# One half of a swapped key goes from ScalarE to VectorE, in two heads of each group

### What is the reference?

```python
q = (h @ wq + bq).reshape(b, s, H, HD).transpose(0, 2, 1, 3)
k = (h @ wk + bk).reshape(b, s, H, HD).transpose(0, 2, 1, 3)
...
q = q * cos + _rotate_half(q) * sin
k = k * cos + _rotate_half(k) * sin
scores = jnp.einsum('bhqd,bhkd->bhqk', q, k) / math.sqrt(HD)
...
probs = jax.nn.softmax(scores.astype(jnp.float32), axis=-1).astype(q.dtype)
out = jnp.einsum('bhqk,bhkd->bhqd', probs, v)
```

### What was edited?

In heads 3 and 4 of each group, 32 in all, ScalarE copies only one half of the key; VectorE copies the other, after it has multiplied the query by the cosines and before it adds the query's sines. A semaphore of its own tells GpSimd that VectorE's half is there.

```diff
             def sines(n, a):
                 pool.wait_ge(s_sh, 2 * n + a + 1)
+                if a == 1 and n % GH >= 2:
+                    pool.wait_ge(s_half_sh, n // GH * 2 + n % GH - 1)
                 tt(sh[:, a, :], sh[:, a, :], rope[:, 1, :], ALU.mult).then_inc(s_rs, 1)
...
-                A(sh[0:64, a, :], ps[64:128, bank, :], ACT.Identity, bias=bias[64:128, :])
-                A(sh[64:128, a, :], ps[0:64, bank, :], ACT.Identity, bias=bias[0:64, :]).then_inc(s_sh, 1)
+                ins = A(sh[0:64, a, :], ps[64:128, bank, :], ACT.Identity, bias=bias[64:128, :])
+                if a == 0 or hh < 2:
+                    ins = A(sh[64:128, a, :], ps[0:64, bank, :], ACT.Identity, bias=bias[0:64, :])
+                ins.then_inc(s_sh, 1)
...
-            def rotate(G, g, hh, a):
+            def cosines(G, g, hh, a):
                 n = 4 * G + hh
-                bank = PJ + 2 * (hh % 2) + a
                 c0 = COL[("bq", "bk")[a]] + 4 * g + hh
                 dve.wait_ge(s_sh, 2 * n + a + 1)
-                v.scalar_tensor_tensor(rc[:, a, :], ps[:, bank, :], vec[:, c0:c0 + 1], rope[:, 0, :], ALU.add, ALU.mult)
-                v.drain()
+                v.scalar_tensor_tensor(rc[:, a, :], ps[:, PJ + 2 * (hh % 2) + a, :], vec[:, c0:c0 + 1], rope[:, 0, :],
+                                       ALU.add, ALU.mult)
+                v.drain()
+
+            def rotated(G, hh, a):
+                n = 4 * G + hh
                 dve.wait_ge(s_rs, 2 * n + a + 1)
                 v.tensor_tensor(qk[:, hh % 2, a, :], rc[:, a, :], sh[:, a, :], ALU.add).then_inc(s_rope, 1)
+
+            def rotate(G, g, hh, a):
+                cosines(G, g, hh, a)
+                rotated(G, hh, a)
+
+            def half_swapped(G, g, hh):
+                c0 = COL["bk"] + 4 * g + hh
+                dve.wait_ge(s_QK, 8 * G + 8 + 2 * hh + 2)
+                v.tensor_scalar(sh[64:128, 1, :], ps[0:64, PJ + 2 * (hh % 2) + 1, :], vec[0:64, c0:c0 + 1], None,
+                                ALU.add).then_inc(s_half_sh, 1)
...
                         if 1 <= hh < 3:
-                            rotate(G, g, hh + 1, 0)
+                            cosines(G, g, hh + 1, 0)
+                            half_swapped(G, g, hh + 1)
+                            rotated(G, hh + 1, 0)
                             rotate(G, g, hh + 1, 1)
```

More of the change, by code:

```diff
@@ L289, in decoder @@
         s_sh = sem("sh")
+        s_half_sh = sem("half_sh")
         s_rs = sem("rs")
```

### What did one profiled run look like?

How to read it: one execution, slowest core, us unless ns; L and a number is a source line. 1 busy time by engine, 2 the same in 40 slices (tenths; PEclk the granted TensorE clock), 3 DMA queues, 4 the chain that set the end, 5 groups by cost and what they waited for, 6 DMA issues and landing times.

```text
span 2044.0 us, 22151 instructions
## 1 busy us (share of the span) xinstructions
PE 1810.9 (89%) x7392; PEld 1300.7 (64%) x7392; DVE 1277.2 (62%) x2631; ACT 1058.8 (52%) x2190; POOL 682.2 (33%) x469
## 2 busy tenths in 40 slices
PE   8797888888879688999989888999989999999797
PEld 3343466666555566777755776777747877777576
DVE  4777487877775567777765667777765553343412
ACT  6786366657662445666642445666622254444221
POOL 2465345645542334234231223323402221212122
PEclk9898989999898899999999999999989999999899
DMA  6324554343442752332441433233243433332340
GB/s 243 124 93 155 206 196 149 124 170 120 183 185 85 257 201 103 139 144 89 169 201 66 186 141 144 98 139 139 89 200 123 170 120 143 124 124 83 124 146 40
DMA packets 36977, 293.05 MB, mean 143 GB/s; under 512 B 4464, under 2 KB 4848, under 8 KB 19968
## 3 DMA queue, kind: packets, MB, share of 16 engines
q1 hardware_dynamic: 36576, 290.55, 38.1%
q10 hardware_dynamic: 288, 1.10, 0.1%
HBM read 217.19 MB, written 74.45 MB: 143 GB/s over the span
## 4 chain that ended last, share of the span: by engine, by line
PE 52%; ACT 14%; DVE 14%; DVEq 6%; POOL 5%; DMA 4%; issue 4%; ACTq 1%; SPq 0%; POOLq 0%
PE ps L1256 10%; PE ps L1258 10%; PE ps L1257 10%; PE ps L1329 7%; PE ps L1297 5%; PE ps L1248 3%; PE ps L1237 3%; DVE wkv L962 2%; DVE qk L865 2%; ACT signs L655 2%; ACT sh L677 2%; ACT sh L678 2%; DMA ws<-in_wset 1%; ACT PrPT L686 1%; DMA qk<-in_W 1%
## 5 line engine op out<-in xcount | busy, mean ns | idle before, releaser
L1256 PE MATMUL ps<-xh,w 128*128 128x512 f32 x768 | 303.9, 396 | 5.6 <-ACT rc L793 2.7
L1258 PE MATMUL ps<-xh,w 128*128 128x512 f32 x768 | 299.9, 390 | 0.0
L1257 PE MATMUL ps<-xl,w 128*128 128x512 f32 x768 | 299.8, 390 | 0.0
L655 ACT ACTIVATE signs<-tk,cand,sgn 128x512 bf16<-128x512 f32 x248 | 199.7, 806 | 176.4 <-DVE cand L911 165.4
L496 POOL TENSOR_TENSOR sh<-sh,rope 128x512 f32<-128x512 f32 x128 | 172.6, 1350 | 352.0 <-ACT sh L678 351.4
L1329 PE MATMUL ps<-PrPT,Vg 128*128 128x512 f32 (+3 forms) x512 | 169.7, 478 | 73.2 <-ACT PrPT L690 71.7
L1256 PE MATMUL ps<-w,oh 128*128 128x512 f32 x448 | 184.7, 412 | 4.2 <-POOL ol L515 4.2
L871 DVE TENSOR_REDUCE nmax<-ps 128x1 f32<-128x128 f32 (+3 forms) x256 | 115.4, 486 | 103.7 <-PE ps L1299 98.7
L1329 PEld LDWEIGHTS ps<-PrPT,Vg 128*128 128x128 f32 x512 | 89.7, 207 | 141.6 <-issue 105.0
L510 POOL TENSOR_TENSOR ol<-of,oh 128x512 fp32r<-128x512 f32 x64 | 82.5, 1289 | 285.6 <-ACT oh L702 285.4
L1257 PE MATMUL ps<-w,oh 128*128 128x512 f32 x448 | 177.7, 397 | 0.0
(11 more groups left out here) (183 smaller groups left out, 3737.3 us busy)
## 6 DMA issues: line engine op xcount, KB each, us to landing
w<-w_scratch SPq DMA_DIRECT2D x72, 2048.0 KB, 7.9
w_scratch<-w SPq DMA_DIRECT2D x24, 2048.0 KB, 10.3
ws<-in_wset SPq DMA_DIRECT2D x48, 512.0 KB, 5.5
kvr_scratch<-h SPq DMA_DIRECT2D x48, 256.0 KB, 2.0
wkv<-kvr_scratch SPq DMA_DIRECT2D x16, 768.0 KB, 4.2
qk<-in_W SPq DMA_DIRECT2D x4, 1024.0 KB, 9.1
sim_scratch<-simst SPq DMA_DIRECT2D x4, 1024.0 KB, 4.9
wkv<-in_x SPq DMA_DIRECT2D x4, 1024.0 KB, 5.1
```

What stands on the lines that cost most here:

```text
L655: ins = A(signs[:, t - STRUCK, :], tk[:, t, :], ACT.Sign, bias=cand[:, t:t + 1].bitcast(F32), scale=sgn[:, t:t + 1], accum_out=cnt[:, t:t ...
L1256: mm(dst, ah, bh, start=start, stop=False, skip_group_check=True)
L1257: mm(dst, ah, bl, start=False, stop=False, skip_group_check=True)
L1258: ins = mm(dst, al, bh, start=False, stop=stop, skip_group_check=True)
```

### How long did it take before?

| | value |
|---|---|
| time, median of 3 runs | 2048.25 us (2046.26 to 2049.39) |
| the profiled execution | 2046.14 us, span 2044.0 us |
| TensorE matmuls busy | 1810.9 us (89%) |
| VectorE busy | 1277.2 us (62%) |
| ScalarE busy | 1058.8 us (52%) |
| GpSimd busy | 682.2 us (33%) |
| mean granted TensorE clock | 0.953 |
| chain that ended last, by engine | TensorE 52%, ScalarE 14%, VectorE 14% |
| the half copies into `sh`, L677 | 128 in all, 87.7 us, 685 ns each |
| `weigh_values` (L1329) idle before it, put down to ScalarE's L690 | 71.7 us, 49 times |
| `h` (L1102), idle of VectorE before it, put down to TensorE | 90.9 us, 16 times |
| `scores` (L1297), idle before it, put down to VectorE | 0.8 us, once |

### What did the forecast say?

TensorE was taken to bound the attention, its matmuls busy 89% of the span. The sum 20 x 0.68 + 12 x 0.15 = 15 us (8 us if GpSimd is first), taken as 13 us, gave 2035 us, between 2026 and 2043.

### Faster or slower?

The edit saved 0.54% of the run time.

The changed kernel takes 2036.81 us (median of 6 runs, 2033.06 to 2037.34); the kernel before, run beside it, takes 2047.37 us (6 runs, 2045.20 to 2049.39). The ratio is 0.9946, 95% interval 0.9933 to 0.9959: 10.6 us faster. The profiled execution has a span of 2035.0 us against 2044.0 us.

A forecast was written before the change was run, and what follows sets the result against it.

The forecast's parts named there:

- a sum of 15 us: Gain over the changed heads if VectorE is first: 20 x 0.68 + 12 x 0.15 = 15 us.
- heads where VectorE comes late: Some heads where VectorE comes late from its search lose a little; forecast taken as 13 us.
- the sum's term for batch one: Batch one's changed heads, by the sum: 4 x 0.68 + 4 x 0.15 = 3.3 us gained.
- The step at TensorE's wait: Before the weighing of the values: idle time falls from 1.08 us to about 0.4 us, at most 0.68 us a head.
- The number of heads: Relief counted in 32 heads: at most 32 x 0.68 = 22 us.
- The race for the key's rotation: Query's addition against GpSimd's key sines: VectorE first keeps 0.68 us a head, sum 15 us; GpSimd first 0.3 us, sum 8 us.
- The third heads of batches two and three: Among 12 third heads where the key's addition meets GpSimd's product again: 0.15 us each.
- The way to the other side: VectorE's half late or slowed, plus blocked addition: scores 0.9 us later in half the heads, 14 us more, 2062 us; slower 0.06.

### Why was the prediction right, and where it was not?

Measured were 10.6 us, 2036.81 us against 2035 predicted. The forecast was a gain of 13 us, a sum of 15 us less 2 us for heads where VectorE comes late. The direction came out and the size nearly; the sum's term for batch one had the wrong sign.

**The main cause.** The kernel is faster because ScalarE makes one half less of the next head's key ahead of the copy of the transposed probabilities that TensorE waits for. In a head of the last batch TensorE's idle time before the weighing of the values fell from 1.08 us to 0.39 us, and that batch's sixteen heads from 252.3 us to 246.8 us, 0.68 us for each of its eight changed heads. With the half taken from ScalarE and given to nobody, the kernel took 15.4 us less; with VectorE making it, 10.6 us less.

**The step at TensorE's wait** (idle time near 0.4 us, at most 0.68 us for a head): right, 0.39 us.

**The number of heads** (32, each with 1.08 us of idle time to shorten): 29. Ahead of the third head in the first group of batches one to three TensorE had waited 0.11, 0.00 and 0.00 us. The sum gave these three heads 0.15 us each, so that the slip cost it 0.5 us.

**The race for the key's rotation** (if VectorE is first with the query's addition, the whole gain stays in undisturbed heads; if GpSimd is first, 0.3 us): VectorE was first in all 32 heads. It was no open race: GpSimd's sines of the key wait for VectorE's half, and VectorE adds the query right behind that half, 0.11 us before the sines start. The addition took 0.69 us in each head and the sines 1.71 us instead of 1.27 us. In the 17 undisturbed heads the rotation ended 1.89 us after the weighing's start, ahead of the scores at 2.23 us, and the whole gain stayed. The other outcome was seen in batch one with the half left out altogether, so that GpSimd waited for nobody: the query's addition took 1.80 us and a fourth head kept 0.3 us, as reckoned.

**The third heads of batches two and three** (0.15 us each, since the key's addition meets GpSimd's product again): right in kind and size, in six of the eight. Scores that had started 2.42 us after the weighing started 2.99 us after it, which leaves 0.69 - 0.57 = 0.12 us. With GpSimd's products moved elsewhere in both kernels the change was worth 17.5 us instead of 10.6 us, and 4.9 and 4.4 us in these two batches instead of 2.7 and 3.4 us. With ScalarE making both halves in these heads the two batches took the same time within 0.3 us.

**The term that was mis-sized: batch one.** "Some heads where VectorE comes late from its search lose a little", 2 us in all below the sum. By the sum batch one was to give 4 x 0.68 + 4 x 0.15 = 3.3 us; it lost 1.4 us, 4.7 us less than the sum had. The 2 us were an allowance, worked out from nothing, and it is by that allowance that the forecast lies as near as it does. In batch one VectorE does a step of the threshold search in front of the rotation, and in the third head of the second group it made its half 0.78 us after ScalarE's; the key's addition then ended 3.71 us after the weighing's start instead of 2.36 us, and TensorE waited 1.37 us. Over the four third heads of the batch these waits came to 3.8 us, against 0.8 us before. With ScalarE making both halves in the third heads of the first three batches they were 0.1 us, the kernel took 2033.1 us, 3 to 4 us less than the change, and by the profiled pair all of it came from batch one (304.2 us against 307.8 us).

**The way to the other side** named VectorE's half made late, or slowed by ScalarE reading the same bank. Late it was: in six heads of batch one, in five by 0.78 us and in one by 2.9 us, and that is the term above (in two heads of the next batches it came 2.45 us late, and TensorE waited for neither). Slowed it wasn't: 743 to 746 ns in all 32 heads, and 743 to 745 ns with the half moved behind the query's addition, where ScalarE had left the bank. The Trainium skill's page "PSUM — Partial Sum Buffer", section "PSUM bank collisions raise a hardware error", says that two engines may be in one bank at once if they are in different quarters of the partitions; here ScalarE read partitions 64 to 127 and VectorE 0 to 63, and these durations show no wait.

**Left open.** By batch the attention gave -1.4 + 2.7 + 3.4 + 5.4 = 10.1 us in the profiled pair; the rest of the span grew by 1.1 us. It grew in every variant, by 0.5 to 2.6 us, mainly between the batches, where nothing was changed. What does it was not traced. Nor is it known how much of batch one's 1.4 us is scatter: in that batch stretches from head to head where nothing was changed also differ between profiles by up to 1 us. Three profiles bear on it (304.2 and 304.4 us without VectorE's half in its third heads, 307.8 us with it), and so do the waits, but the intervals of the ratios of the timed pair just overlap (0.9918 to 0.9945 and 0.9933 to 0.9959).

### What carries over to other kernels?

Work taken from an engine that another waits for is worth its duration only until the next wait that ends last: read the slack of that one too, head by head, before summing. Where the engine that takes the work has other duties in some stages, price each stage by itself: here one edit brought 5.4 us in the batch with idle helpers and lost 1.4 us in the busiest, and leaving 12 of its 32 places out made the kernel no slower, by the medians 3.7 us faster still. Where a semaphore of the moved work releases the rival engine, look whether it settles the order of two steps that would otherwise race. And a control with the side edit alone is needed when an experiment moves something else: the move that took a 10 us wait away cost 22.6 us by itself.

### What did the runs show of the hardware?

VectorE and GpSimd hold each other up when VectorE's operands lie in SBUF, and the record of the instruction that waits grows. VectorE's addition of two SBUF tensors took 0.69 us alone and 1.74 us when it started 0.07 us after GpSimd's product of 1.26 us; GpSimd's next product then took 1.72 us. Started 0.11 us after the addition, GpSimd's sines took 1.71 us instead of 1.27 us. VectorE's cosines, with one operand in PSUM, took 0.75 us beside the sines as elsewhere. Even a step on 128x2 elements took 1.28 us beside the sines, and 0.16 us with GpSimd idle. This matches the Trainium skill's page "SBUF — State Buffer", section "Who interferes with whom", by which a VectorE instruction with two SBUF inputs and a GpSimd instruction that reads SBUF share a port that the first to issue keeps for its whole length.

VectorE's scaling of 128x384 and 128x512 probabilities, with one tensor in SBUF and a scalar for each partition, took 0.82 us for the two with GpSimd idle and 4.77 us beside two subtractions of 128x1024 on GpSimd, 4.84 us together.

VectorE's half copy of 64x512 from PSUM took 0.744 us, ScalarE's 0.686 us: moving the half made it no cheaper, only parallel.
